# Values as seven quarter products, and a changed order of evictions and weight units, in an attention and feed-forward layer

**Profile.** How to read it: one execution, slowest core, us unless ns; L and a number is a source line. 1 busy time by engine, 2 the same in 40 slices (tenths; PEclk the granted TensorE clock), 3 DMA queues, 4 the chain that set the end, 5 groups by cost and what they waited for, 6 DMA issues and landing times.

```text
span 1154.1 us, 18363 instructions; the slowest of 8 cores (1151.5 to 1154.1 us)
## 1 busy us (share of the span) xinstructions
PE 1141.4 (99%) x6143; PEld 599.4 (52%) x6143; DVE 609.5 (53%) x907; ACT 447.9 (39%) x737; POOL 279.7 (24%) x354
## 2 busy tenths in 40 slices
PE   9999999999999999999999999999999999999996
PEld 3444444444444455454454557888874444444442
DVE  4556455642353233454323467776666665576864
ACT  4444233331232021222211334666564452346664
POOL 0000000000000011122111235532333334279882
PEclk9999999999999999999999999999999999999998
DMA  7555366662253161476656665776446654677662
GB/s 186 152 169 186 89 200 201 201 174 101 77 162 96 21 114 57 118 176 157 148 121 170 178 183 152 226 210 195 139 130 184 190 175 127 176 226 216 241 222 89
DMA packets 141932, 182.77 MB, mean 158 GB/s; under 512 B 44048, under 2 KB 95504, under 8 KB 141840
## 3 DMA queue, kind: packets, MB, share of 16 engines
q1 hardware_dynamic: 134512, 155.92, 47.3%
q0 software_dynamic: 7328, 25.69, 7.5%
HBM read 108.18 MB, written 64.49 MB: 150 GB/s over the span
## 4 chain that ended last, share of the span: by engine, by line
PE 91%; POOL 3%; DVE 2%; DMA 2%; issue 1%; ACT 0%; DVEq 0%; POOLq 0%; SPq 0%; ACTq 0%
PE ps L736 25%; PE ps L737 25%; PE ps L738 25%; PE ps L904 3%; PE ps L903 3%; PE ps L905 3%; PE ps L906 3%; PE ps L902 3%; PE ps L907 3%; DMA TP<-ka 1%; PE ps L825 1%; POOL X L684 1%; POOL SU L669 1%; POOL SU L670 1%; DMA STG<-x 0%
## 5 line engine op out<-in xcount | busy, mean ns | idle before, releaser
L669 POOL TENSOR_TENSOR SU<-TP 128x256 f32<-128x256 f32 x48 | 42.5, 885 | 181.2 <-DVE TP L1084 135.9
L1143 DVE TENSOR_TENSOR OUT<-SN,ps 128x512 f32<-128x512 f32 x94 | 64.0, 681 | 35.8 <-PE ps L738 34.7
L637 POOL DMA_DIRECT2D Z<-xtok x16 | 8.9, 555 | 289.2 <-PE ps L738 288.3
L1143 DVE TENSOR_TENSOR SN<-SN,ps 128x512 f32<-128x512 f32 x72 | 49.2, 683 | 36.6 <-PE ps L738 35.7
L706 POOL DMA_DIRECT2D x1t<-XTS x32 | 24.5, 767 | 173.7 <-ACT XTS L1349 172.9
L1333 ACT ACTIVATE PROB<-ps,NEGM 128x512 f32<-128x512 f32 (+3 forms) x36 | 22.6, 633 | 102.8 <-DVE NEGM L1036 102.8
L1349 ACT COPY XTS<-ps 128x512 f32<-128x512 f32 x32 | 18.4, 585 | 111.4 <-PE ps L825 111.4
L1068 DVE SCALAR_TENSOR_TENSOR Z<-ps,RZ,Z 128x512 f32<-128x512 f32 x16 | 12.0, 749 | 73.8 <-PE ps L907 71.7
L1455 ACT ACTIVATE OUT<-OUT 128x512 f32<-128x512 f32 x32 | 20.1, 628 | 62.7 <-DVE OUT L1143 62.7
L670 POOL TENSOR_TENSOR SU<-TP 128x256 f32<-128x256 f32 x48 | 42.1, 877 | 6.9
L684 POOL TENSOR_TENSOR X<-X,RR 128x512 f32<-128x512 f32 x30 | 40.8, 1373 | 11.1 <-DVE RR L1185 11.0
(11 more groups left out here) (449 smaller groups left out, 3502.4 us busy)
## 6 DMA issues: line engine op xcount, KB each, us to landing
STG<-x1t SPq DMA_DIRECT2D x64, 256.5 KB, 5.0
STG<-x SPq DMA_DIRECT2D x56, 256.0 KB, 5.5
WA<-wc SPq DMA_DIRECT2D x28, 512.0 KB, 6.9
Z<-xtok POOLq DMA_DIRECT2D x16, 512.0 KB, 4.7
x<-Z POOLq DMA_DIRECT2D x16, 512.0 KB, 4.9
x1t<-XTS POOLq DMA_DIRECT2D x32, 256.0 KB, 2.8
ka<-OUT SPq DMA_DIRECT2D x32, 256.0 KB, 3.3
r<-OUT SPq DMA_DIRECT2D x32, 256.0 KB, 3.0
```

The lines of the kernel that those rows point to most:

```text
L669: step(gp.tensor_tensor(s1, a21, a22, op=ALU.add))
L1143: ve.tensor_tensor(out, a, ps, op=ALU.add).then_inc(count, 1)
```

**Old kernel.**

| what | value |
|---|---|
| median of 3 runs | 1156.09 us (1155.3 to 1159.65) |
| profiled execution: its time, span of its slowest core | 1155.7 us, 1154.1 us |
| TensorE (PE) busy | 1141.4 us (99%) |
| VectorE (DVE), ScalarE (ACT), GpSimd (POOL) busy | 609.5, 447.9, 279.7 us (53%, 39%, 24%) |
| TensorE's share of the chain that ended last | 91% |
| DMA over the span | 182.77 MB, mean 158 GB/s |

**Task.**

```python
kv = x @ W.T                       # W is [2D, D]: keys, then values
K, V = kv[..., :d], kv[..., d:]
scores = jnp.einsum('bqd,bkd->bqk', x, K) + mask      # causal mask
a = x + jnp.einsum('bqk,bkd->bqd', softmax(scores), V)
x = layernorm(x + a)
x_prev = x shifted by one token
xr, xk = mu_r * x + (1 - mu_r) * x_prev, mu_k * x + (1 - mu_k) * x_prev
r = sigmoid(xr @ W_r.T)
k = square(relu(xk @ W_k.T))
x = layernorm(x + x + r * (k @ W_v.T))
```

**Change tried.** Three things are changed together.

1. Keys are no longer made. The scores x (x Wk^T)^T are made as (x Wk) x^T: the kernel makes queries x Wk (32 tiles, 24 matmuls each, as the keys before), stores them in DRAM as float32 and loads them back for the scores; the split x itself stands in for the keys.
2. Values are made from quarters with seven products (`product_v`) of 12 matmuls for each half block of 256 rows (eight half blocks), in place of eight. This needs combinations of x (`s_sums`, four VectorE sums for each of 16 units) and of the value weights (four more weight units, `wv`). Two products are added in PSUM onto the bank of an earlier one. VectorE adds up the results; ScalarE and VectorE split them. Token blocks 2 and 3 of the values are spilled to DRAM and loaded back.
3. The order is changed: ScalarE evicts query tiles while VectorE sums weights; of the 12 feed-forward weight units two go with the queries, five with the values, and five with the attention of query tiles 12 to 8. GpSimd issues their stores.

```diff
+    PRODV = {1: ("11", 0), 2: ("12", 1), 3: (2, 2), 4: ("22", 6), 5: (3, 3), 6: (0, 4), 7: (1, 5)}
+    ORDER_V = (1, 6, 7, 5, 2, 4, 3)
+    UNIT_A = {12: 7, 11: 8, 10: 9, 9: 10, 8: 11}
+    UNIT_V = {0: 2, 1: 3, 3: 4, 4: 5, 5: 6}
...
 def sync_program(sy):
+        loads("xq3")
+        loads("xq0", 0, 5)
+        for i in range(4):
+            sy.wait_ge(st_v[i], 64)
+        sy.wait_ge(pe_v, v_made(7, 7))
+        load_v(2)
+        sy.wait_ge(pe_v, v_made(7, 2))
+        load_v(3)
+        loads("xq0", 5)
+        loads("xq2", 0, 5)
...
 def tensor_program(te):
-        for ss in range(2, 16):
-            kind, h, tt = proj(ss)
...
+        for t in range(1, 4):
+            x = XT[t]
+            for j in range(8):
+                te.wait_ge(a_q, 8 * (t - 1) + j + 1)
+                for i, cc in enumerate(CC):
+                    if j == 0 and i % 2 == 0:
+                        te.wait_ge(v_x, x_done(t, i // 2))
+                    mm = triple(PS[j], wq_at(i, j), (x[0][:, cc, :], x[1][:, cc, :]), i == 0, i == 7)
+                mm.then_inc(pe_p, 1)
+        def product_v(v, k):
+            t, u = v_block(v), v % 2
+            what, w = PRODV[k]
+            ps, turn = vbank(v, k), vturn(v, k)
+            if k == 2:
+                te.wait_ge(av_u1, v + 1)
+            elif k == 3:
+                te.wait_ge(vv, v_summed(v, 22))
...
+            c = slice(u * 128, (u + 1) * 128)
+            for p in range(4):
+                a = operand(t, p, what)
+                mm = triple(ps, (a[0][:, c], a[1][:, c]), (WY[w][:, 0, p, :], WY[w][:, 1, p, :]),
+                            p == 0 and k not in (2, 3), p == 3, k in (2, 3))
+            mm.then_inc(pe_v, 1)
+        for v in range(8):
+            for k in ORDER_V:
+                product_v(v, k)
...
 def vector_program(ve):
+        def low_plain(k):
+            ve.wait_ge(a_w, k + 1)
+            for ab, hi, lo in plain_parts(k):
+                ins = minus(lo, hi, span(pieces(k), ab))
+            ins.then_inc(v_wp, 1)
+        def t_sums(k):
+            b11, b21, b22, b12 = (pieces(k)[:, i, :] for i in range(4))
+            ve.tensor_tensor(b11, b12, b11, op=ALU.subtract).then_inc(v_step, 1)
+            ve.tensor_tensor(b12, b22, b12, op=ALU.subtract).then_inc(v_step, 1)
...
+            step(ve.tensor_tensor(b22, b22, b11, op=ALU.subtract))
+            ve.tensor_tensor(b21, b21, b22, op=ALU.subtract).then_inc(v_ts, 1)
+        def low_sums(k):
+            ve.wait_ge(a_t, k + 1)
+            for ab, hi, lo in sums_parts(k):
+                ins = minus(lo, hi, span(pieces(k), ab))
+            ins.then_inc(v_w, 1)
...
+        for v in range(8):
+            k = ku(UNIT_V[v]) if v in UNIT_V else None
+            if v > 0:
+                low_v(v - 1, 12)
...
+            if k is not None:
+                low_plain(k)
+            vu2(v)
...
+            if k is not None:
+                t_sums(k)
+            vu3(v)
+            v_sum(v, 22)
...
+            low_v(v, 22)
+            if k is not None:
+                low_sums(k)
...
+            low_v(v, 11)
...
+            v_sum(v, 21)
+            low_v(v, 21)
+            v_sum(v, 12)
+        low_v(7, 12)
         low_st(*N["xq0"])
...
+                    if q in UNIT_A:
+                        low_plain(ku(UNIT_A[q]))
+                        t_sums(ku(UNIT_A[q]))
+                if i == 1 and q in UNIT_A:
+                    low_sums(ku(UNIT_A[q]))
                 if c in ended([(c, g)]):
                     neg_max(c)
...
 def scalar_program(sc):
+        def weights(k, a, b, c):
+            high_plain(k)
+            q_tiles(a, b)
+            high_t(k)
+            q_tiles(b, c)
...
```

More of the change, by code:

```diff
@@ new lines, in build_program, with slots, two @@
+    XS1 = at("XS1", [128, 4096], F32, oE + 16 * KB).rearrange("p (s w) -> p s w", w=512)
+    def slots(name, offs):
+        return [at(f"{name}{m}", [128, 4096], BF16, o).rearrange("p (h c w) -> p h c w", h=2, w=512)
+                for m, o in enumerate(offs)]
+    WQ = [[at(f"WQ{i}{n}", [128, 1024], BF16, (oD + i * 4 * KB if i < 6 else oB + i * 4 * KB) + e * 2 * KB)
+           for e, n in enumerate("HL")] for i in range(NCH)]
+    def two(name, off):
+        return at(name, [128, 8192], BF16, off).rearrange("p (m h c w) -> p m h c w", m=2, h=2, w=512)
@@ L203, in add, with quarters, unit_of @@
         CH.extend(items)
-    def unit(u):
-        d, p = (fk_d, fr_d, fv_d)[u // 4], u % 4
-        add(f"u{u}", [("w", d[c * 128:(c + 1) * 128, h * 512:(h + 1) * 512], u) for c in (p, p + 4) for h in range(2)])
+    def quarters(d, p):
+        return [d[c * 128:(c + 1) * 128, h * 512:(h + 1) * 512] for c, h in ((p, 0), (p + 4, 0), (p + 4, 1), (p, 1))]
+    def unit_of(u):
+        return quarters((fk_d, fr_d, fv_d)[u // 4], u % 4)
     def mixed(x):
@@ L212, in mixed, with ring_place @@
                       for e, c in enumerate((p + 4, p))])
[L214 to L228, removed]
+    add("xq3", [xs(q_d, 3, cc, XQ[3]) for cc in range(NCH)])
+    add("xq0", [xs(q_d, 0, cc, XQ[0]) for cc in range(NCH)])
+    add("xq2", [xs(q_d, 2, cc, XQ[2]) for cc in range(NCH)])
+    add("xq1a", [xs(q_d, 1, cc, XQ[1]) for cc in range(4)])
+    add("xq1b", [xs(q_d, 1, cc, XQ[1]) for cc in range(4, 8)])
     for x in range(32):
         mixed(x)
-    PLACE, NTH, OLD, last = [], [], [], {}
+    def ring_place(n):
+        return n % NST if n < N["m0"][0] else (n - N["m0"][0]) % 4
+    PLACE, NTH, OLD, last, times = [], [], [], {}, {}
     for n in range(len(CH)):
-        i = n % NST if n < N["m0"][0] else (n - N["m0"][0]) % 4
+        i = ring_place(n)
         PLACE.append(i)
         OLD.append(last.get(i))
-        NTH.append(1 if OLD[n] is None else NTH[OLD[n]] + 1)
         last[i] = n
+        times[i] = times.get(i, 0) + 1
+        NTH.append(times[i])
     def landed(wait, n):
@@ new lines, in build_program, with ku, four @@
+    OLD4 = [max((m for m in range(n) if FOURS[m][3] == FOURS[n][3]), default=None) for n in range(len(FOURS))]
+    NTH4 = [sum(1 for m in range(2, n + 1) if FOURS[m][3] == FOURS[n][3]) for n in range(len(FOURS))]
+    WU = [f[0:2] for f in FOURS if f[0] in ("wv", "u")] + [("u", u) for u in range(EARLY, 12)]
+    UNIT_A = {12: 7, 11: 8, 10: 9, 9: 10, 8: 11}
+    UNIT_V = {0: 2, 1: 3, 3: 4, 4: 5, 5: 6}
+    def ku(u):
+        return WU.index(("u", u))
+    def four(kind, a, half=0):
+        return FOURS.index([f for f in FOURS if f[0:3] == (kind, a, half)][0])
@@ new lines, in four_landed, with pieces, x_at, x_done @@
+    def four_landed(wait, n):
+        wait(ld_f[FOURS[n][3]], 64 * NTH4[n])
+    def pieces(k):
+        kind, u = WU[k]
+        if kind == "u" and u >= EARLY:
+            return WS[u % 2]
+        return FOUR[FOURS[four(kind, u)][3]]
+    def x_at(t, p, kind="x"):
+        if t == 1 and kind == "x":
+            return XS1[:, p * 2:p * 2 + 2, :]
+        n = four(kind, t, p // 2)
+        return FOUR[FOURS[n][3]][:, p % 2 * 2:p % 2 * 2 + 2, :]
+    def x_done(t, p):
+        return 2 * p + 2 if t == 0 else 8 + 4 * (t - 1) + p + 1
@@ new lines, in build_program, with s_unit, s_into, s_done @@
+    SORDER = [(0, "x"), (3, "x"), (2, "s"), (1, "s")]
+    def s_unit(i):
+        t, kind = SORDER[i // 4]
+        return t, i % 4, kind
+    def s_into(i):
+        t, p, _ = s_unit(i)
+        return SB[1 if t != 2 else 0][p]
+    def s_done(t, half):
+        return 4 * [q for q, _ in SORDER].index(t) + 2 * half + 2
+    def plain_parts(k):
+        kind, p = WU[k]
+        if kind == "wv":
+            return [((0, 2), WY01[:, :, 0, p, :], WY01[:, :, 1, p, :]),
+                    ((2, 3), WY[2][:, 0, p, :], WY[2][:, 1, p, :])]
+        h, l = UO_P[uo_at(p)]
+        return [((0, 3), h, l)]
@@ new lines, in v_made, with v_summed, vturn, vbank @@
+    def v_made(v, k):
+        return 7 * v + ORDER_V.index(k) + 1
+    SUMS_V = ("u2", "u3", 22, 21, 12)
+    def v_summed(v, what):
+        return 5 * v + SUMS_V.index(what) + 1
+    def vturn(v, k):
+        return 5 * v + GROUP[k]
+    def vbank(v, k):
+        return PS[vturn(v, k) % 8]
+    def v_read(wait, turn):
+        v, g = turn // 5, turn % 5
+        if g == 0:
+            wait(v_p, 4 * v + 2)
+        elif g < 3:
+            wait(vv, v_summed(v, f"u{g + 1}"))
+        else:
+            wait(vv, v_summed(v, {3: 12, 4: 21}[g]))
@@ L263, in G, with v_into, q_out @@
+    def v_into(m):
+        v, c = m // 4, TIMES_V[m % 4]
+        i, j, u, t = c // 10 - 1, c % 10 - 1, v % 2, v_block(v)
+        if t > 1:
+            b = HL[m % 4]
+            return b[:, 0, :], b[:, 1, :]
+        w = slice(j * 512, (j + 1) * 512)
+        return tuple(x[:, 2 * i + u, w] for x in V[t])
+    def q_out(n):
+        return QFIRST[n] if n < 8 else QOUT[1 + n % 2]
     def G(q):
@@ L414, in sync_program, with load_pieces @@
     def sync_program(sy):
[L415 to L420, removed]
+        def load_pieces(u):
+            if u < EARLY + 2:
```

(310 more changed lines are left out.)

465 lines of the change are left out of this document (259 added, 206 removed), and 3 rows, old and new, of the table FOURS.

**Effect.** Run time went up by 2.9%.

The kernel after takes 1190.06 us (median), against 1155.69 for the kernel before in all its executions so far; the ratio is 1.0287, with a 95% interval of 1.0257 to 1.0318. It is slower, by about 34 us where 18 us less was forecast. The profiled execution took 1189.09 us; its slowest core has a span of 1187.5 us, and the cores now lie far apart (1166.8 to 1187.5 us).

A forecast was written before the change was run, and what follows sets the result against it. TensorE was taken to bound the kernel wherever the change acts: 96 fewer matmuls save 20.5 us, giving 1135.6 us; with 2.5 us allowed for new waits, 1138 us was predicted, range 1133 to 1150.

The forecast's parts named there:

- the count of matmuls: Keys and values: 96 fewer matmuls at 0.214 us, 20.5 us, all on the path that sets the end, giving 1135.6 us.
- some 13 us of 18, so the banks should come free in time: Value stage: VectorE needs some 13 us, weight unit included, of each 18.0 us half block, so PSUM banks free in time.
- a unit's 7 us fits beside it: Attention: VectorE is busy 23.3 of 50 us, so a weight unit's 7 us fits beside that work.
- the allowance of 2.5 us for transfers: Mostly where values end and attention begins: 2.5 us for new waits; extra DMA meets transfers of 101 to 177 GB/s.
- The rival that was named: Values to attention: 29 us value reload ahead of queries, late units delay softmax; about 35 us waits, 1170 us; slower: 0.07.

**Why the prediction was wrong.**

**Main cause.** The change moves the weight units of the feed-forward products from the projections, where TensorE never waited for them, to places where they stand in the program of ScalarE and VectorE ahead of work that TensorE needs within the next few microseconds: sums of products in the value stage (the stretch in which the values are made), the exponentials in attention. A unit there waits for DMA: for its quarters (the blocks of the weight that it adds up) to land, and for its predecessor to be stored from the one buffer. With all twelve units left out the changed kernel took 1141.81 us, against 1190.06 with them: 48 us, which show as waits of TensorE and as half clock behind them. Taken out in steps, and compared as the slowest of cores 0 to 3, the five units of attention cost 16.6 us (1186.1 to 1169.5), the five of the value stage 25.3 (to 1144.2), and the two beside the queries 4.8 (to 1139.4).

**Right: the count of matmuls.** The prediction took 96 fewer matmuls at 0.214 us, 20.5 us, to lie on the path that sets the end, for 1135.6 us. Without the units the value stage takes 144.8 to 145.1 us (143.7 by count), attention 366.3 to its last group of products (366.4 before), and the whole 1141.81. About 6 us of that are left over. On core 0, the slowest of the profiled execution, they lie behind attention: what follows the last product with values takes 453.2 us, against 444.8 before. It begins with a wait of 4.2 us for the normalized rows of a query tile and half clock behind it; the rest was not followed up.

**Wrong: "some 13 us of 18, so the banks should come free in time".** This is the step that failed. The prediction added up what VectorE has to do in one half block of values, unit included, found that it fits into the half block, and concluded that TensorE would find its PSUM banks free. The sizes were right: the two subtractions of a unit, estimated at 1.8 and 2.4 us, took 1.76 and 2.29. But the sum of busy time asks if the work fits, when the question was where in the program the engine would stand still. From 268.4 to 283.8 us VectorE did nothing at all, although ScalarE had copied product 1 by 269.0 and TensorE went on making the products to add to it, until it too stopped, for 9.3 us. VectorE's next instruction belonged to a unit, and ScalarE, which has to round that unit first, was waiting for its quarters, which landed at 282 (timelines of VectorE and of ScalarE in the kernel after):

```profile
283.76 1.76 DVE L1206 SCALAR_TENSOR_TENSOR UOP0L<-UOP0H,STA 128x1536 bf16<-128x1536 bf16 x1 [15.35 <-ACT UOP0H L1647]
```

```profile
282.19 1.47 ACT L1647 CAST UOP0H<-STA 128x1536 bf16<-128x1536 f32 x1 [13.23 <-DMA STA<-fr]
```

TensorE goes on without VectorE only as far as free banks and the order of its products allow. The Trainium skill, page "TensorE: Matmul & The Clock Gate", section "Architectural detail: the array is 16× 32×32, not 1× 128×128", says that ScalarE and VectorE are strict FIFO; the trace agrees, with these 15.4 us of idle ahead of a ready sum. The same waits stand in the profile of the kernel before, where they cost nothing: ahead of the first instruction of its units VectorE idled for 33.9 us, until quarters landed, while TensorE waited 2.6 us in all (lines by shape, 0 to 345 us):

```profile
L967 DVE TENSOR_TENSOR UT<-STG,STG 128x512 f32<-128x512 f32 x12 | 8.3, 691 | 33.9 <-DMA STG<-fr 18.5 <-DMA STG<-fk 11.8 <-DMA STG<-fv 3.6
```

The sum also had VectorE alone in it. ScalarE copies product 1 of each half block, and TensorE's first wait of the value stage, 8.1 us, was for that copy: ScalarE had stood 12.9 us on the store of a unit beside the queries. And in the first half block the sum left out four splits of sums of x on VectorE, 4.7 us together.

**Wrong: "a unit's 7 us fits beside it" in attention.** The prediction compared VectorE's busy share there with the length of a unit. The same error: VectorE was busy for less than half of the stage, and still attention grew from 366 us to between 375 and 387 by core. The units wait for stores that land 8 to 17 us after issue and the exponentials wait behind them; beside the units the transposes of the probabilities also took longer to land (by core 5.2 to 10.2 us, against 3.8 to 4.5 before). Without these five units attention is back at 366 to 367 us. How much each of the two cost is not separated.

**Wrong: the allowance of 2.5 us for transfers.** It took mean rates and asked whether there was room. What counts is how long one transfer takes to land when megabytes land beside it: the sixth unit's quarters took 12.8 us behind the 2 MB of sums of x, where the last of the fifth unit's had taken 4.2.

**The rival that was named** had late units delaying the softmax, for 1170 us, and that delay happened. Its other half, values reloaded ahead of the last query chunks, did not: TensorE goes from the last product of values to the first score without a wait. The value stage, where most was lost, was not in it.

**What stays open.** The units were left out whole, with loads, arithmetic and stores. That their arithmetic alone would have been harmless is argued from the trace (VectorE idles while TensorE waits) and was not run; nor was a run made in which the quarters are loaded early into a buffer of their own. With the units taken behind the sums inside the value stage the kernel still took 1181.9 us on cores 0 to 3, with the waits moved from VectorE's sums to ScalarE's copies, so a better order within the stage is not shown to be enough.

**What to carry to other kernels.**

Before putting background work on an engine that also empties PSUM, write down for each piece what it waits for, and when that lands with everything else that is in flight; the share of busy time says nothing on this. It follows, though no run here tried it, that work that waits for DMA belongs where the engine's next deadline is further away than the longest landing, or else needs its inputs a whole stage ahead and more than one buffer. In the old profile, look at the idle time ahead of the work that is to be moved, also where it cost nothing. When a wait is found, test by leaving the suspect work out: here two attempts to reorder it only moved the waits, and leaving it out showed what it costs.

**What the runs showed of the hardware.**

The landing of a transfer depended strongly on its neighbours. With the weight units beside them, the DMA transposes of the probabilities took a median of 10.2 us from issue to landing on the slowest core, and 5.2 to 9.5 on the others; before they took 3.8 to 4.5 by core, and with the five units of attention left out 3.2 to 3.3 on cores 0 to 3. The DMA views, first of the kernel after from 540 to 700 us, then of the kernel before from 520 to 680 us:

```profile
PT<-PH SPq DMA_TRANSPOSE x15, 10.2
```

```profile
PT<-PH SPq DMA_TRANSPOSE x19, 4.1
```

The mean rates of the two stretches differ by less, 200 and 159 GB/s. In the same way, on the slowest core of the kernel after, loads of 256 KB (the quarters fr) took 2.9 to 6.5 us, and 12.0 to 12.8 us right behind a load of 2 MB. And after a stop of TensorE of 8.1 us its granted clock was 1.2 GHz for the next eight matmuls, which cost some 1.7 us more; the mean granted clock of the stretch from 190 to 210 us, with two such stops, is 0.67.
